# Split keys copied inside SBUF by sixteen transfers instead of through DRAM

## The chip, the cores and the metric

The kernel runs on one core of a Trainium2 chip. The metric is device time in microseconds of one execution; the median of several executions is compared. One execution was also recorded by the hardware profiler; all rows below are of it.

## What is computed

The input is `x` of shape (8, 512, 128): eight sequences of 512 tokens with 128 channels. Three steps follow, each on a layernorm of the running `x`:

```python
x = x + 0.5 * ffn(layernorm(x))          # routed to one of 8 experts, capacity 512 tokens each
x = x + attn(layernorm(x))
x = x + 0.5 * ffn(layernorm(x))

# attn, 16 heads of 8 channels, blocks of 64 queries:
qkv = x @ w_qkv
local  = softmax(q . k of the 64 keys around each query) @ v     # window -32 .. +31
global = softmax(q . every 64th key) @ v
attn = (local + global) @ w_out + b_out
```

The ffn sends each token to the expert of its largest gate, multiplies the expert's output by the gate, and drops tokens beyond the capacity.

## The kernel before

The eight sequences are pipelined. A round works on several sequences at once, each in another stage: x (load), p (first statistics), a (first ffn), b (keys, queries, values, and the maxima of the logits), c (the attention proper), d, e (second ffn), f (its rest and the store). Stage b runs in eight of the rounds; the texts below call these rounds 1 to 8. Each engine has its own list of instructions for a round, written out by hand in `body` of that engine, and takes them in order; semaphores join the engines. SP issues all transfers, from one queue, in the order of its own `body`: `stack`, `store`, `load`, `place_max`.

The local logits are matmuls in 16-bit floats. Queries and keys are split into high and low parts, and the three products that matter are stacked as rows: `STACK` = 48 rows for a pair of heads (2 heads x 8 channels x 3 terms), then 64 rows for the mask and 2 rows for the maxima. `ks[pb]` holds the keys in this form, with 8 pairs and two variants `v` (shifted by 64 keys) side by side in each row; `qx[pb]` holds the queries. `q3` and `k3` hold the parts as they come out of the engines, 128 channels on 128 partitions with 3 terms each. So 16 partitions x 3 terms of `k3` have to become 48 partitions of `ks`, for each pair and variant.

Before the change this goes through DRAM. In `stack` SP waits for the low part of the queries (VectorE, L1174), stores `q3` to `q_dram` (L372), waits for the low part of the keys (L1176), stores `k3` to `k_dram` (L375), waits for the first store, issues two loads of the query rows (L379), waits for the second store, and issues two loads of the key rows (L384). TensorE waits for both sets of rows ahead of the first logits of stage b (`logits(r, "b", 0)`, the matmul at L678). Its list has two sets of experts of stage a and the bias of stage e ahead of that, and the experts of stage e right behind it. VectorE takes the maxima of these logits (L1212) after the sum at L1124. ScalarE may write `q3` and `k3` of the next round (`higher_parts`) once the stores of this one are done.

After `stack`, SP stores a result (L407, from round 4 on) and loads an `x` (L365, until round 5); in round 1 it also loads the constant rows of the second buffer. Then `place_max` writes the maxima to DRAM (L395) and back into rows of `qx` (L399), twice per round.

## Time and profile before

| | us |
|---|---|
| median of 3 runs | 446.53 (446.38 to 449.09) |
| the profiled execution | 447.0 |
| its span, first to last instruction | 444.8 |
| outside the span | 2.2 |

In that span TensorE's matmuls are busy for 356.5 us, VectorE for 336.5, ScalarE for 249.0, GpSimd for 175.2; the DMA engines move 26.75 MB. The time of the profiled execution is the span and what lies around it. A busy share is a mean over the span; what sets the end is read from the chain of waits. In rows of the timeline a bracket at the end is the idle time of that engine just before the row, and what ended it.

### The profile page before, as it was taken

The page shows a single profiled execution, that of the slowest core. Times are in us where ns is not written, and L with a number is a line of the kernel's source. Part 1 is how long each engine was busy: PE and PEld are TensorE (multiplying, and loading weights), DVE is VectorE, ACT ScalarE, POOL GpSimd, SP SyncE. Part 2 cuts the span into 40 slices and gives each one's busy share as a digit, 9 for nine tenths or more (in the row PEclk, how much of TensorE's full clock was granted, in tenths as well). Part 3 has the DMA queues.
Part 4 walks back from the last instruction along what each step waited for, and adds up shares of the span by engine and source line. Part 5 has one row for each costly group of instructions (what it writes and reads, how often), then busy time and mean ns, then how long its engine had stood idle before and what let it go on. Part 6 is the DMA issues. An engine that isn't in the chain of part 4 may idle for free.

```text
span 444.8 us, 11629 instructions
## 1 busy us (share of the span) xinstructions
PE 356.5 (80%) x4419; PEld 241.3 (54%) x4419; DVE 336.5 (76%) x969; ACT 249.0 (56%) x600; POOL 175.2 (39%) x255
## 2 busy tenths in 40 slices
PE   0284786987797989989988898999999895899573
PEld 0222634764683568547654666466747574676320
DVE  6754678487968896889788978896699665966553
ACT  0332431773386549755875487657865792385223
POOL 4435032204122436244733464357245731033316
PEclk9996677899999989999999999999999996999859
DMA  5700495082019000910074005500540063000000
GB/s 168 167 29 0 125 155 123 6 175 33 3 53 158 2 3 5 181 50 3 4 152 78 4 4 134 75 3 3 136 72 4 4 149 59 4 4 26 0 25 24
DMA packets 26724, 26.75 MB, mean 60 GB/s; under 512 B 3885, under 2 KB 22381, under 8 KB 26669
## 3 DMA queue, kind: packets, MB, share of 16 engines
q1 hardware_dynamic: 26668, 26.01, 27.9%
q8 instruction: 35, 0.57, 0.6%
q14 instruction: 21, 0.16, 0.1%
HBM read 17.09 MB, written 8.91 MB: 58 GB/s over the span
## 4 chain that ended last, share of the span: by engine, by line
PE 37%; DVE 26%; DMA 21%; ACT 7%; issue 5%; POOL 1%; SPq 1%; DVEq 0%; POOLq 0%; ACTq 0%
DMA ks<-k_parts 14%; DVE xn L1063 7%; PE bank_S L678 7%; DMA k_parts<-k 5%; ACT scaled L863 5%; DVE rmax L1212 4%; PE bank_T L570 4%; PE bank_Y L623 4%; PE bank_Y L614 3%; PE bank_O L697 3%; PE bank_Y L616 3%; PE bank_Y L615 3%; PE bank_T L560 2%; DVE st L1033 2%; PE bank_T L602 2%
## 5 line engine op out<-in xcount | busy, mean ns | idle before, releaser
L863 ACT ACTIVATE scaled<-bank_Y,gms 128x128 f32<-128x128 f32 x336 | 94.0, 378 | 76.7 <-PE bank_Y L616 75.9
L678 PE MATMUL bank_S<-qx,ks 114*128 114x128 f16 (+1 forms) x1024 | 76.3, 225 | 19.4 <-DMA ks<-k_parts 12.2
L1212 DVE TRANSPOSE_TENSOR_REDUCE rmax<-bank_S 128x32 f32<-128x1024 f32 x64 | 77.4, 1228 | 7.8 <-PE bank_S L678 7.8
L678 PEld LDWEIGHTS bank_S<-qx,ks 114*128 114x128 f16 (+1 forms) x1024 | 64.6, 101 | 33.0 <-DMA ks<-k_parts 16.6
L878 ACT ACTIVATE pr<-bank_S 128x1024 f32<-128x1024 f32 x64 | 65.0, 1030 | 18.6 <-PE bank_S L678 17.9
L476 POOL TENSOR_TENSOR twos<-scaled 128x256 f32<-128x256 f32 x32 | 24.3, 760 | 98.1 <-ACT scaled L863 98.1
L462 POOL TENSOR_TENSOR rstd<-ve,mhalf 128x4 f32<-128x4 f32 x24 | 24.5, 1020 | 91.1 <-DVE ve L1041 91.1
L614 PE MATMUL bank_Y<-we_hi,xt_lo 128*128 128x512 f16 x128 | 51.9, 406 | 7.1 <-DVE odd L1141 3.1
L615 PE MATMUL bank_Y<-we_hi,xt_hi 128*128 128x512 f16 x128 | 51.6, 403 | 0.0
L616 PE MATMUL bank_Y<-we_lo,xt_hi 128*128 128x512 f16 x128 | 51.3, 401 | 0.0
L1063 DVE TENSOR_SCALAR xn<-x,mv,rstd 128x128 f32<-128x128 f32 x96 | 46.2, 572 | 5.5 <-POOL rstd L462 5.5
L560 PE MATMUL bank_T<-cst,xn 128*128 128x128 f32 x96 | 21.5, 319 | 23.0 <-DVE xn L1063 12.1
L492 POOL TENSOR_TENSOR fours<-scaled 128x512 f32<-128x512 f32 x20 | 25.7, 1284 | 33.7 <-ACT scaled L863 33.7
L697 PE MATMUL bank_O<-pr,va 128*9 128x64 f32 x2048 | 37.4, 219 | 0.0
L614 PEld LDWEIGHTS bank_Y<-we_hi,xt_lo 128*128 128x128 f16 x128 | 13.1, 102 | 41.8 <-issue 27.9
L697 PEld LDWEIGHTS bank_O<-pr,va 128*9 128x9 f32 x2048 | 29.0, 90 | 7.8 <-issue 3.6
L1141 DVE SCALAR_TENSOR_TENSOR acc<-bank_Y,gms,acc 128x128 f32<-128x128 f32 x64 | 21.9, 343 | 10.9 <-PE bank_Y L616 10.0
L560 PEld LDWEIGHTS bank_T<-cst,xn 128*128 128x128 f32 x96 | 12.6, 152 | 29.5 <-DVE onesb L1027 10.1
L1075 DVE TENSOR_REDUCE lmax<-bank_T 128x4 f32<-128x32 f32 (+1 forms) x11 | 2.3, 207 | 31.8 <-PE bank_T L570 31.8
L1033 DVE BATCH_NORM_STATS2 st<-x 128x6 f32<-128x128 f32 x96 | 20.7, 277 | 3.5 <-POOL x L482 2.0
L931 ACT ACTIVATE osb<-bank_O 128x512 f32<-128x512 f32 x32 | 19.3, 602 | 6.9 <-PE bank_O L697 6.9
L570 PEld LDWEIGHTS bank_T<-wg_s,xt 128*128 128x128 f32 x128 | 18.3, 218 | 8.6 <-issue 4.4
(117 smaller groups left out, 687.9 us busy)
## 6 DMA issues: line engine op xcount, KB each, us to landing
ks<-k_parts SPq DMA_DIRECT2D x16, 384.0 KB, 7.8
k_parts<-k SPq DMA_DIRECT2D x8, 432.0 KB, 2.9
q_parts<-q SPq DMA_DIRECT2D x8, 384.0 KB, 2.4
qx<-q_parts SPq DMA_DIRECT2D x16, 192.0 KB
ks<-in_k_rows SPq DMA_DIRECT2D x2, 1056.0 KB
qx<-in_q_rows SPq DMA_DIRECT2D x2, 1056.0 KB
x<-in_x SPq DMA_DIRECT2D x8, 256.0 KB, 5.3
out<-y SPq DMA_DIRECT2D x8, 256.0 KB, 4.3
```

Of the source, the lines that this page charges most:

```text
L560: last = nc.tensor.transpose(T[:, t * P:(t + 1) * P], xn[f][:, t, :], ident)
L570: last = nc.tensor.matmul(T[:, at:at + E], xt[f][:, t * P:(t + 1) * P], wg_s[:, :], start=True, stop=True, skip_group_check=True)
L614: nc.tensor.matmul(out, lo, we_hi[:, cols], start=True, stop=False, skip_group_check=True)
L615: nc.tensor.matmul(out, hi, we_hi[:, cols], start=False, stop=False, skip_group_check=True)
L616: nc.tensor.matmul(out, hi, we_lo[:, cols], start=False, stop=True, skip_group_check=True).then_inc(full[f"Y{n}"], 1)
L678: last = nc.tensor.matmul(bank[s][:, c * P:(c + 1) * P], ks[pb][0:rows, c, n % 2, (n // 2) * P:(n // 2 + 1) * P], qx[pb][0:rows, c, :, n * ...
L697: last = nc.tensor.matmul(O[32 * c:32 * c + VW, j * P + (n % 2) * W:j * P + (n % 2 + 1) * W], va[pb][:, n, h, :], pr[n % 2][:, h, :], star ...
L863: last = nc.scalar.activation(scaled[f][:, t % 2, slot, :], bank[n][:, (e - first) * P:(e - first + 1) * P], ACT.Copy, scale=gms[:, t, f, ...
L878: nc.scalar.activation(pr[n % 2][:, :, :].rearrange("p h w -> p (h w)"), bank[s][:, :], ACT.Exp).then_inc(read[s], 1)
L1033: last = nc.vector.bn_stats(st[f][:, t, :], src[:, t, :])
L1063: nc.vector.tensor_scalar(xn[f][:, t, :], src[:, t, :], mv[f][:, t, 0:1], rstd[f][:, t:t + 1], ALU.subtract, ALU.mult)\
L1212: nc.vector.tensor_reduce(rmax[:, n // 4, :, n % 4, :], bank[s][:, :].rearrange("p (h v q) -> p h v q", v=2, q=32), AX.X, ALU.max, apply_t ...
```

## The change

SP no longer stores `k3` to DRAM. As soon as the low part of the keys is there it issues sixteen transfers, one for each variant and pair, that copy 16 partitions of `k3` (3 terms, 512 keys) into 48 rows of `ks`, from SBUF to SBUF. The wait for the queries in DRAM and the two loads of the query rows come behind them. The semaphore `k_stacked` now counts 16 transfers (`STACKED` = 2 x 8 x 16 = 256). Ahead of the store of a result and the load of an `x` SP waits for all sixteen. ScalarE's `higher_parts` waits for the stack of the round before instead of the store.

```diff
+STACKED = 2 * PAIRS * 16
...
-        k_dram = nc.dram_tensor("k_parts", (P, TERMS, KEYS), F16).ap()
...
-        signal("k_in_dram", 16)
-        signal("k_stacked", 2 * 16)
+        signal("k_stacked", STACKED)
...
                 sp.wait_ge(sems["k_lo_ready"], r.nth("k_lo_ready", 1, "b"))
                 sp.nop(nofuse=True)
-                sp.dma_start(k_dram, k3[:, :, :]).then_inc(sems["k_in_dram"], 16)
+                for v in range(2):
+                    for c in range(PAIRS):
+                        sp.dma_start(ks[pb][0:STACK, c, v, :], k3[2 * DH * c:2 * DH * (c + 1), :, v * W:v * W + SEQ])\
+                            .then_inc(sems["k_stacked"], 16)
                 sp.wait_ge(sems["q_in_dram"], r.nth("q_in_dram", 16, "b"))
                 sp.nop(nofuse=True)
                 for j in range(2):
                     sp.dma_start(qx[pb][24 * j:24 * j + 24, :, j, :], q_dram.rearrange("(c j d) t w -> j (d t) c w", c=PAIRS, j=2)[j])\
                         .then_inc(sems["q_spread"], 16)
-                sp.wait_ge(sems["k_in_dram"], r.nth("k_in_dram", 16, "b"))
-                sp.nop(nofuse=True)
-                for v in range(2):
-                    sp.dma_start(ks[pb][0:STACK, :, v, :], k_dram.rearrange("(c jd) t w -> (jd t) c w", c=PAIRS)[:, :, v * W:v * W + SEQ])\
-                        .then_inc(sems["k_stacked"], 16)
...
+                if "b" in r.stages and ("f" in r.stages or "x" in r.stages):
+                    sp.wait_ge(sems["k_stacked"], r.nth("k_stacked", STACKED, "b"))
+                    sp.nop(nofuse=True)
                 if "f" in r.stages:
                     store(r)
...
-                    pe.wait_ge(sems["k_stacked"], r.nth("k_stacked", 2 * 16, "b"))
+                    pe.wait_ge(sems["k_stacked"], r.nth("k_stacked", STACKED, "b"))
...
-                    act.wait_ge(sems["k_in_dram"], r.last("k_in_dram", "b"))
+                    act.wait_ge(sems["k_stacked"], r.last("k_stacked", "b"))
```

## Rows read from the trace of the kernel before

**Rows 1.** The page, shares of the chain that ended last, by line.
```profile
DMA ks<-k_parts 14%; DVE xn L1063 7%; PE bank_S L678 7%; DMA k_parts<-k 5%; ACT scaled L863 5%; DVE rmax L1212 4%; PE bank_T L570 4%; PE bank_Y L623 4%; PE bank_Y L614 3%; PE bank_O L697 3%; PE bank_Y L616 3%; PE bank_Y L615 3%; PE bank_T L560 2%; DVE st L1033 2%; PE bank_T L602 2%
```

**Rows 2.** The chain of round 6: start us, us, what.
```profile
271.30 2.90 DMA k_parts<-k
...
274.61 8.90 DMA ks<-k_parts
```

**Rows 3.** Timeline, TensorE's first logits of stage b, rounds 1 to 8: start, us.
```profile
62.58 1.07 PE L678 MATMUL bank_S<-qx,ks 112*128 112x128 f16 x16 [0.36 <-DMA ks<-k_parts]
...
103.08 1.07 PE L678 MATMUL bank_S<-qx,ks 112*128 112x128 f16 x16 [2.67 <-DMA ks<-k_parts]
...
144.70 1.07 PE L678 MATMUL bank_S<-qx,ks 112*128 112x128 f16 x16 [2.42 <-DMA ks<-k_parts]
...
191.60 1.07 PE L678 MATMUL bank_S<-qx,ks 112*128 112x128 f16 x16 [1.53 <-DMA ks<-k_parts]
...
237.79 1.07 PE L678 MATMUL bank_S<-qx,ks 112*128 112x128 f16 x16 [0.92 <-DMA ks<-k_parts]
...
283.55 1.07 PE L678 MATMUL bank_S<-qx,ks 112*128 112x128 f16 x16 [0.50 <-DMA ks<-k_parts]
...
327.86 1.07 PE L678 MATMUL bank_S<-qx,ks 112*128 112x128 f16 x16
...
370.93 1.89 PE L678 MATMUL bank_S<-qx,ks 112*128 112x128 f16 x16 [3.85 <-DMA ks<-k_parts]
```

**Rows 4.** Timeline, SP's issue of the key store, rounds 1 to 8: start, us.
```profile
49.56 0.34 SPq L375 DMA_DIRECT2D k_parts<-k  x1
...
90.34 0.33 SPq L375 DMA_DIRECT2D k_parts<-k  x1
...
132.09 0.33 SPq L375 DMA_DIRECT2D k_parts<-k  x1
...
178.32 0.33 SPq L375 DMA_DIRECT2D k_parts<-k  x1
...
225.11 0.34 SPq L375 DMA_DIRECT2D k_parts<-k  x1
...
271.30 0.34 SPq L375 DMA_DIRECT2D k_parts<-k  x1
...
315.58 0.33 SPq L375 DMA_DIRECT2D k_parts<-k  x1
...
359.37 0.33 SPq L375 DMA_DIRECT2D k_parts<-k  x1
```

**Rows 5.** SP's issues by line (ns min/median/max), and one pair from the timeline.
```profile
L384 SPq DMA_DIRECT2D ks<-k_parts x16: 307/386/472, 52.5 to 363.1; - x16
...
L395 SPq DMA_DIRECT2D max_parts<-nmax x16: 562/576/639, 72.2 to 389.6; - x16
...
L399 SPq DMA_DIRECT2D qx<-max_parts x32: 598/598/702, 75.9 to 392.1; - x32
...
253.35 1.25 SPq L399 DMA_DIRECT2D qx<-max_parts  x2
```

**Rows 6.** Timeline, SP's issues of both loads in round 3: start, us.
```profile
134.05 0.74 SPq L379 DMA_DIRECT2D qx<-q_parts  x2
136.72 0.82 SPq L384 DMA_DIRECT2D ks<-k_parts  x2
```

**Rows 7.** DMA rate from 136.70 to 145.00 us, 40 slices of 0.21 us.
```profile
GB/s 118 94 49 5 44 39 79 94 183 355 390 212 148 123 143 138 153 138 128 148 143 153 143 133 133 153 136 138 146 131 131 118 143 138 163 180 158 96 0 0
```

**Rows 8.** Stretches: length, busy PE, PEld, DVE, ACT, POOL, clock, DMA share, GB/s.
```profile
102.00:103.00 1.00, 0.00 (x0) 0.00 (x0) 0.00 (x0) 0.00 (x0) 0.90 (x2) 1.00 0.26 59
...
368.00:369.00 1.00, 0.00 (x0) 0.00 (x0) 0.52 (x1) 0.31 (x1) 0.00 (x0) 0.67 1.15 149
```

**Rows 9.** Timeline, VectorE's first maxima of rounds 2 and 6: start, us.
```profile
103.73 2.38 DVE L1212 TRANSPOSE_TENSOR_REDUCE rmax<-bank_S 128x32 f32<-128x1024 f32 x2 [2.26 <-PE bank_S L678]
...
284.56 2.37 DVE L1212 TRANSPOSE_TENSOR_REDUCE rmax<-bank_S 128x32 f32<-128x1024 f32 x2
```

## The prediction, made before the change was run

> **What bounds the kernel now.** I read the page's chain of waits first. No engine is busy all the time there; the largest single item of the chain is a transfer, the load of the split keys from DRAM into the stacked rows [rows 1]. The chain of one steady round shows how it sits there: VectorE writes the low part of the keys, SP issues the store to DRAM, 2.90 us later that has landed, SP issues the loads, and 8.90 us after the first of these two issues TensorE starts the first logits of stage b [rows 2]. So 12.25 us lie between the issue of the store and TensorE's start (283.55 - 271.30).
>
> A chain shows what came last, not by how much. For that I took the first matmul after the wait in each of the eight rounds; the bracket is what TensorE stood idle [rows 3], and the issue of the key store in the same round is the zero of the clock [rows 4]. Call **T** the time from that issue to the matmuls, and R the point at which TensorE would have been ready (T less the bracket):
>
> round 1: T 13.02, idle 0.36, R 12.66
> round 2: 12.74, 2.67, 10.07
> round 3: 12.61, 2.42, 10.19
> round 4: 13.28, 1.53, 11.75
> round 5: 12.68, 0.92, 11.76
> round 6: 12.25, 0.50, 11.75
> round 7: 12.28, none, 12.28
> round 8: 11.56, 3.85, 7.71
>
> The brackets add up to 12.25 us. That is the most that a faster path for the keys can give; a path that takes longer than T has no such limit, and every round pays. The question is therefore one number: the new T.
>
> **The change, part by part.**
>
> *Removed:* the store of 432 KB and the wait for it, 2.9 us of the chain [rows 2]; and two issues of loads. All in front of the loads that remain.
>
> *Added:* sixteen issues on SP's queue, 48 KB each, one behind the other. Their price isn't in the trace, since no transfer there goes from SBUF to SBUF, so I bound it by the issues that are [rows 4, 5]. They fall in two groups. Where both sides of the transfer are counted alike in the code (L375: 128 rows of 1728 on both sides [rows 4]; L384: 48 by 8 by 512 on both) one issue takes 0.33 to 0.39 us. Where they are counted differently (L395: 128 rows of 32 into 16 by 8 by 32; L399: 8 by 256 into one row with 8 by 256) it takes 0.576 and 0.598, though these are the smallest transfers of the kernel. Size doesn't order these rows, form does. The new transfer writes 48 rows of 512 and reads 16 partitions by 3 terms by 512: counted differently, and nearest to L395. Two such issues in a row take 1.25 us, which is 2 x 0.598 and a gap of 0.05; so the spacing is 0.626 (L395) to 0.648 (L399). I take 0.64. Sixteen: 10.24 us. Bounds: 0.60 at the low end (L395 at its fastest, 0.562, with a smaller gap), 0.65 at the high end; if form didn't matter, 0.43 (0.386 + 0.05).
>
> *The data of these transfers* costs nothing beside that. One transfer is 48 rows of 1 KB, three for each of 16 DMA engines. In round 3 the load of the keys ran with little before it: from its start at 136.72 [rows 6] the rate of the DMA engines, once settled, stays between 118 and 180 GB/s until the bytes end [rows 7], with the load of x in the last part of it. At 140 GB/s 48 KB are 0.35 us, at the lowest 0.42. Both are less than 0.64, so the issue sets the pace and covers the data. The source was DRAM there; if SBUF as the source made one transfer take 0.9 us, the cover would be gone, T would be 18.1 us and the time 484; no row points that way, so it gets 0.02 and no place in the range.
>
> *Moved:* the two issues of the query rows stood ahead of the wait for the key store. They now stand behind the sixteen. Their own wait, for the queries in DRAM, ended long before. In round 3 they were issued at 134.05 [rows 6], and the rate of the DMA engines fell to 5 GB/s in the fourth slice after 136.7 (a slice is 0.21 us), so their bytes ended near 137.3 [rows 7]: 3.25 us after issue. With 0.4 us until the semaphore is seen (my estimate, from the few tenths between the end of the bytes near 144.5 in that row and TensorE's start at 144.70) it is 3.65.
>
> *Sum:* new T = 10.24 + 0.05 + 3.65 = 13.94 us. The queries, not the keys, land last: the last key transfer is issued at 9.6.
>
> *The wait for the stack ahead of store and load.* Queued behind it on SP: the store of the result, the load of x, then the maxima, which come over 20 us after the key store in the steady rounds. Store and load go out a few microseconds later than now; x is read one round later, and the result's buffer is written again only late in the round. I cost it at nothing. It also takes these two transfers out of the way of the stack, a gain that T has already, since in round 3 the queries had landed before the load of x was issued.
>
> *ScalarE's wait* moves from the key store to the stack of the round before, a whole round old: nothing.
>
> *Where the lateness goes.* New T less old T, by round: 0.92, 1.20, 1.33, 0.66, 1.26, 1.69, 1.66, 2.38; together 11.1 us. Not all reaches the end. In round 2 VectorE stood idle for 2.26 us ahead of the first maxima, so all of it does; in round 6 it comes to them without a wait, one microsecond after the matmuls start [rows 9], and with the first eight of these done after half of their 1.07 us some 0.5 us are swallowed there; but the chain of that round runs from the matmuls through the experts to ScalarE, which has no such slack. I take 0.85 of the sum: 9.4 us.
>
> Span 444.8 + 9.4 = 454.2; with the 2.2 us around the span (447.0 - 444.8) the profiled execution would be 456.4. The profiled one is 0.5 above the median of the runs, so the median: 446.5 + 9.4, say **456.0**.
>
> **A rule that speaks against this.** The Trainium skill (DMA: Bandwidth & Descriptors, "Issuing engines are not separate DMA queues") says the sequencer's time to start a DMA is usually small beside the DMA itself. By that rule the sixteen issues would hide under their data and the first rival below would come about. The rows disagree for this form: 0.58 to 0.60 us of issue against 0.35 to 0.42 us of data for 48 KB.
>
> **Rivals.**
>
> *1. The form doesn't matter (faster).* Place: SP's queue between the key store's issue and the query rows'. Price: 16 x 0.43 + 0.05 + 3.65 = 10.6 us. Then rounds 1 to 6 get their bracket back as far as R allows: 0.36 + 2.1 + 2.0 + 1.53 + 0.92 + 0.50, and round 8 gets 1.0; 8.4 x 0.85 = 7 us faster, **439.5**. It decides from a T of about 12.5, which is a spacing of 0.55. For it: the two kinds that are counted alike cost this [rows 4, 5], and every round has more of them. Against it: both kinds that are counted differently do not. The Trainium skill (SBUF — State Buffer, "Door 1: The DMA port swizzle") measures 104 GB/s for a transfer on 16 partitions; that would make 48 KB 0.47 us, T 11.2 and this rival 441, and under 0.64 it changes nothing.
>
> *2. Dear, but swallowed.* T is as forecast, and the round takes it up: rounds 5 to 7 lose nothing because VectorE is the bound there, rounds 1 to 4 lose half (2.05), round 8 all (2.38): 4.4 us, **451**, and less if more is swallowed. For it: [rows 9]. Against it: the chain goes through the transfer in every round [rows 2].
>
> *3. TensorE's clock falls too.* In round 8 TensorE stands still from 367.08, and in the slice from 368 the granted clock falls towards the lower of its levels (0.67 as the mean of 2.4 and 1.2 GHz parts); in round 2, after 2.67 us of idle, it is still 1.00 [rows 8]. With 1.2 us more idle in rounds 2 and 3 it may fall there. The 16 matmuls then take 1.89 instead of 1.07 (the work of 370.93 against that of 103.08 [rows 3]), and what follows scales alike for some 3 us: 2 us a round, **460**.
>
> **How the numbers follow.** Forecast 0.62; rival 1 0.15; rival 2 0.12; rival 3 0.09; data slower than issue 0.02. Around the forecast: a spacing of 0.60 makes T 13.3, 5.1 us more than now (451.5); a spacing of 0.65, a landing of 3.85 and full pass-through make it 14 us more (460.5). The range takes in rival 2 with what swallows more, and rival 3, and leaves out rival 1 and the slow data: **447 to 462**. The measurement can tell about 1% (4.5 us) from no change. Faster by over 1% is rival 1 but for its edge, 0.14; within 1% is most of rival 2 and that edge, 0.12; slower is the rest, 0.74.
>
> **What would show it.** SP's queue after the change: sixteen issues some 0.6 us apart (right), or 0.4 (rival 1). The releaser of the first logits of stage b: the query rows, not the keys. T near 14 us in all rounds, idle brackets on TensorE of 1.7 to 6 us. The rate of the DMA engines during the sixteen: near 80 GB/s; at 118 or more the pace is the data's. If T is right and the time isn't, the pass-through is the step that failed. I am wrong altogether if the issue is cheap between two SBUF tensors.

## The result, and the profile after

The changed kernel takes **482.72 us**, the median of four runs (480.01 to 483.63), against 446.45 us for the kernel before in the same set of runs (444.98 to 449.09): a ratio of 1.0781 [1.0735, 1.0826], slower by 36 us. The forecast was 456.0 with a range from 447 to 462. The sign came out as forecast; the size did not, by more than 26 us, and the time lies outside the range.

The profiled execution took 480.01 us with a span of 477.6 us, 32.8 us more than before (444.8). It is the fastest of the four runs, so the medians lie somewhat further apart; these 32.8 us are what the trace has to explain. Where a median and its ratio do not fit together, as in e6 below, the median is of all runs and the ratio leaves out those in a slower state of the chip.

The page's chain of waits after the change, shares by line; it answers to [rows 1]. The transfer through DRAM has gone from the top, and SP's queue itself has taken its place:

```profile
SPq L376 14%; DVE xn L1063 8%; PE bank_S L678 7%; ACT scaled L863 4%; PE bank_Y L614 4%; PE bank_Y L623 3%; PE bank_Y L615 3%; PE bank_T L570 3%; PE bank_Y L616 3%; PE bank_O L697 3%; DMA ks<-k 3%; DVE rmax L1212 3%; PE bank_T L706 2%; DVE st L1033 2%; PE bank_T L560 2%
```

"SPq" is SP busy with starting transfers. The end of the chain in round 6 shows it at its place (start, us, what); it answers to [rows 2]. Ahead of these lines stand fifteen issues of L376 one behind the other, from 293.17 on:

```profile
302.19 0.59 SPq L376
302.78 0.04 issue
302.82 3.31 DMA ks<-k
306.13 2.10 issue
308.24 1.86 PE bank_S L678 x16
```

The last key transfer is issued at 302.82 and has landed at 306.13. TensorE starts 2.10 us after that (2.8 to 3.5 us in the other rounds), and for these the chain has no name ("issue"): it is the query rows that are still on the way, as the bracket of round 8 below says.

SP's sixteen issues in the eight rounds, start and length of the group; they answer to [rows 4]:

```profile
48.99 10.28 SPq L376 DMA_DIRECT2D ks<-k  x16
...
93.27 11.18 SPq L376 DMA_DIRECT2D ks<-k  x16
...
139.24 10.96 SPq L376 DMA_DIRECT2D ks<-k  x16
...
190.72 11.04 SPq L376 DMA_DIRECT2D ks<-k  x16
...
241.98 10.79 SPq L376 DMA_DIRECT2D ks<-k  x16
...
293.17 10.25 SPq L376 DMA_DIRECT2D ks<-k  x16
...
341.70 11.33 SPq L376 DMA_DIRECT2D ks<-k  x16
...
388.55 11.19 SPq L376 DMA_DIRECT2D ks<-k  x16
```

TensorE's first logits of stage b in the same rounds, with the time that it stood idle in brackets; they answer to [rows 3]:

```profile
63.66 1.05 PE L678 MATMUL bank_S<-qx,ks 112*128 112x128 f16 x16 [2.60 <-issue]
...
109.53 1.86 PE L678 MATMUL bank_S<-qx,ks 112*128 112x128 f16 x16 [6.19 <-issue]
...
155.09 1.86 PE L678 MATMUL bank_S<-qx,ks 112*128 112x128 f16 x16 [5.38 <-issue]
...
206.30 1.86 PE L678 MATMUL bank_S<-qx,ks 112*128 112x128 f16 x16 [3.82 <-issue]
...
257.44 1.87 PE L678 MATMUL bank_S<-qx,ks 112*128 112x128 f16 x16 [3.69 <-issue]
...
308.24 1.86 PE L678 MATMUL bank_S<-qx,ks 112*128 112x128 f16 x16 [3.30 <-issue]
...
357.43 1.05 PE L678 MATMUL bank_S<-qx,ks 112*128 112x128 f16 x16 [3.57 <-issue]
...
404.20 1.86 PE L678 MATMUL bank_S<-qx,ks 112*128 112x128 f16 x16 [7.56 <-DMA qx<-q_parts]
```

Start of the matmuls less start of the first issue is T, and T less the bracket is R, as before:

| round | T before | T after | later by | idle after | R before | R after | the 16 matmuls, before and after |
|---|---|---|---|---|---|---|---|
| 1 | 13.02 | 14.67 | 1.65 | 2.60 | 12.66 | 12.07 | 1.07, 1.05 |
| 2 | 12.74 | 16.26 | 3.52 | 6.19 | 10.07 | 10.07 | 1.07, 1.86 |
| 3 | 12.61 | 15.85 | 3.24 | 5.38 | 10.19 | 10.47 | 1.07, 1.86 |
| 4 | 13.28 | 15.58 | 2.30 | 3.82 | 11.75 | 11.76 | 1.07, 1.86 |
| 5 | 12.68 | 15.46 | 2.78 | 3.69 | 11.76 | 11.77 | 1.07, 1.87 |
| 6 | 12.25 | 15.07 | 2.82 | 3.30 | 11.75 | 11.77 | 1.07, 1.86 |
| 7 | 12.28 | 15.73 | 3.45 | 3.57 | 12.28 | 12.16 | 1.07, 1.05 |
| 8 | 11.56 | 15.65 | 4.09 | 7.56 | 7.71 | 8.09 | 1.89, 1.86 |

Two things are to be read from it. R, the point at which TensorE would be ready, is within 0.6 us of where it was in every round, so nothing ahead of this wait got slower and the added time is idle time. And the sixteen matmuls now run at the lower clock in five rounds (2 to 6) where they ran at the higher one before. The column "later by" adds up to 23.85 us; that leaves 32.8 - 23.85 = 9 us for something else, which e1 below places.

Stretches of the changed kernel, columns as in [rows 8] (length, busy PE, PEld, DVE, ACT, POOL, granted clock, DMA share, GB/s): the time of the sixteen issues in round 6, then the start of the logits there; the start of the logits in round 7:

```profile
295.00:303.00 8.00, 7.11 (x108) 3.96 (x105) 7.13 (x16) 6.51 (x17) 2.98 (x4) 1.00 0.43 78
...
307.00:308.00 1.00, 0.00 (x0) 0.00 (x0) 0.00 (x0) 0.00 (x0) 0.87 (x2) 0.98 0.80 229
308.00:309.00 1.00, 0.77 (x8) 0.80 (x9) 0.00 (x0) 0.00 (x0) 0.04 (x1) 0.50 0.14 40
309.00:310.00 1.00, 1.00 (x12) 1.00 (x10) 0.72 (x1) 0.00 (x0) 0.00 (x0) 0.50 0.00 0
310.00:311.00 1.00, 1.00 (x4) 0.34 (x3) 1.00 (x2) 0.00 (x0) 0.00 (x0) 0.50 0.00 0
311.00:312.00 1.00, 1.00 (x5) 0.46 (x4) 0.66 (x1) 0.53 (x3) 0.00 (x0) 0.81 0.00 0
...
357.43:358.43 1.00, 1.00 (x17) 1.00 (x18) 0.35 (x1) 0.00 (x0) 0.00 (x0) 1.00 0.01 3
```

While the keys are on the way the DMA engines move 78 GB/s at a share of 0.43. They are not the limit. In round 6 TensorE has stood still since 304.94, and the clock is at the lower level (0.50 of 2.4 GHz, 1.2 GHz) when its matmuls begin; only in the slice from 311 does it return. In round 7 it stays at the higher level.

SP's issues of both kinds, ns as min, median and max; they answer to [rows 5]:

```profile
L376 SPq DMA_DIRECT2D ks<-k x128: 577/595/1662, 49.0 to 399.2; - x128
...
L381 SPq DMA_DIRECT2D qx<-q_parts x16: 378/442/507, 59.4 to 400.4; - x16
```

VectorE's first maxima of round 6, which came without a wait before [rows 9]:

```profile
309.28 2.38 DVE L1212 TRANSPOSE_TENSOR_REDUCE rmax<-bank_S 128x32 f32<-128x1024 f32 x2 [2.76 <-PE bank_S L678]
```

### The profile page after: what moved, and what is told of

Its sections match the earlier page's. It is cut to its first block, busy times and chain, and to the rows that moved or that the text cites. A ratio compares the mean times of both kernels' runs of the same rounds, so it can differ in the third digit from the quotient of the medians.

```text
span 477.6 us, 11733 instructions
## 1 busy us (share of the span) xinstructions
PE 363.1 (76%) x4419; PEld 245.9 (51%) x4419; DVE 337.5 (71%) x969; ACT 249.1 (52%) x600; POOL 175.2 (37%) x255
## 4 chain that ended last, share of the span: by engine, by line
PE 38%; DVE 25%; SPq 15%; issue 9%; ACT 7%; DMA 5%; POOL 1%; DVEq 0%; POOLq 0%; ACTq 0%
SPq L376 14%; DVE xn L1063 8%; PE bank_S L678 7%; ACT scaled L863 4%; PE bank_Y L614 4%; PE bank_Y L623 3%; PE bank_Y L615 3%; PE bank_T L570 3%; PE bank_Y L616 3%; PE bank_O L697 3%; DMA ks<-k 3%; DVE rmax L1212 3%; PE bank_T L706 2%; DVE st L1033 2%; PE bank_T L560 2%
## 5 line engine op out<-in xcount | busy, mean ns | idle before, releaser
L678 PE MATMUL bank_S<-qx,ks 114*128 114x128 f16 (+1 forms) x1024 | 80.4, 233 | 43.6 <-issue 31.2
L678 PEld LDWEIGHTS bank_S<-qx,ks 114*128 114x128 f16 (+1 forms) x1024 | 68.5, 105 | 57.0 <-issue 43.2
L476 POOL TENSOR_TENSOR twos<-scaled 128x256 f32<-128x256 f32 x32 | 24.4, 761 | 128.0 <-ACT scaled L863 128.0
L614 PE MATMUL bank_Y<-we_hi,xt_lo 128*128 128x512 f16 x128 | 54.3, 424 | 6.2 <-DVE odd L1141 2.9
L615 PE MATMUL bank_Y<-we_hi,xt_hi 128*128 128x512 f16 x128 | 53.8, 420 | 0.0
L616 PE MATMUL bank_Y<-we_lo,xt_hi 128*128 128x512 f16 x128 | 53.1, 415 | 0.0
L1063 DVE TENSOR_SCALAR xn<-x,mv,rstd 128x128 f32<-128x128 f32 x96 | 47.2, 585 | 5.5 <-POOL rstd L462 5.5
L1141 DVE SCALAR_TENSOR_TENSOR acc<-bank_Y,gms,acc 128x128 f32<-128x128 f32 x64 | 22.0, 344 | 19.6 <-PE bank_Y L616 18.8
L616 PEld LDWEIGHTS bank_Y<-we_lo,xt_hi 128*128 128x128 f16 x128 | 13.6, 106 | 18.7 <-issue 6.2
```

What stands on the lines that cost most here:

```text
L614: nc.tensor.matmul(out, lo, we_hi[:, cols], start=True, stop=False, skip_group_check=True)
L615: nc.tensor.matmul(out, hi, we_hi[:, cols], start=False, stop=False, skip_group_check=True)
L616: nc.tensor.matmul(out, hi, we_lo[:, cols], start=False, stop=True, skip_group_check=True).then_inc(full[f"Y{n}"], 1)
L678: last = nc.tensor.matmul(bank[s][:, c * P:(c + 1) * P], ks[pb][0:rows, c, n % 2, (n // 2) * P:(n // 2 + 1) * P], qx[pb][0:rows, c, :, n * ...
L1063: nc.vector.tensor_scalar(xn[f][:, t, :], src[:, t, :], mv[f][:, t, 0:1], rstd[f][:, t:t + 1], ALU.subtract, ALU.mult)\
```

## The experiments

Every ratio stands against the kernel before, run on the same chip.

**The clock (e1).** Matmuls into the bank that the first logits overwrite, ahead of TensorE's wait. They keep TensorE at work while it waits and leave the path of the keys as it is.

```diff
                 if n == 0 and stage == "b":
+                    warm(r, s, use, 14, 14)
                     pe.wait_ge(sems["k_stacked"], r.nth("k_stacked", STACKED, "b"))
```

> The changed kernel with fourteen matmuls of 512 columns put ahead of TensorE's wait for the stack, into the bank that the logits then overwrite; 14 x 0.216 us are 3.0 us of work inside idle stretches of 2.6 to 7.6 us. Theory (of the 32.8 us that the span grew, 23.9 are lateness of the stack, and about 9 come from the lower clock behind the longer idle stretch in rounds 2 to 6, about 1.8 a round): T stays at 15 to 16 us, the 16 matmuls of rounds 2 to 6 take 1.07 instead of 1.86 us, and the time falls by 7 to 10 us, to about 474. Rival (the chain loses its time to lateness alone and the clock costs nothing): the matmuls are quick, and the time stays within 3 us of the changed kernel's 482.7.

472.38 us, ratio 1.0537 [1.0445, 1.0628], some 10 us less than the changed kernel. T is even a little longer (15.17, 16.30, 15.78, 15.97, 15.53, 16.20, 15.69 and 15.73 us, together 126.4 against 124.3). Round 6, from the timeline of TensorE:

```profile
304.68 1.05 PE L679 MATMUL bank_S<-qx,ks 112*128 112x128 f16 x16 [1.42 <-issue]
```

In rounds 3 to 6 the sixteen matmuls take 1.05 us again; in round 2, with 3.20 us of idle left behind the added matmuls, and in round 8, with 4.53, they still take 1.86. What is left obeys a simple sum: T is 126.4 - 100.4 = 26.0 us longer than before over the eight rounds, and the span 471.5 - 444.8 = 26.7 us.

The rows place the other 9 us of the changed kernel too. They lie outside T, between the start of these matmuls and SP's first issue for the keys of the next round (in round 8, the end of the span). Longer than before by, in us:

| stretch behind the matmuls of round | 1 | 2 | 3 | 4 | 5 | 6 | 7 | 8 |
|---|---|---|---|---|---|---|---|---|
| changed kernel | 1.85 | 0.70 | 2.01 | 2.17 | 2.22 | 1.43 | -0.39 | -0.47 |
| e1 | 2.56 | 0.27 | -0.26 | -0.03 | -0.03 | -0.02 | -0.40 | -1.59 |

(Ahead of round 1 it is -0.57 and 0.25.) In rounds 3 to 6, where e1 keeps the clock up, the stretch is as before; in the changed kernel it is 7.83 us longer in these four. So the clock is worth some 8 us, and behind rounds 4 to 6 lateness goes through to the end in full. The 1.85 us behind round 1 are no matter of these matmuls, which take 1.05 there. In that round the constant rows of the second buffer and the load of an `x` stand behind the stack on SP's queue, so they start later too, and the maxima come behind them. SP's issues before (first three lines) and after:

```profile
53.38 0.41 SPq L411 DMA_DIRECT2D ks<-in_k_rows  x1
72.24 0.64 SPq L395 DMA_DIRECT2D max_parts<-nmax  x1
75.92 1.35 SPq L399 DMA_DIRECT2D qx<-max_parts  x2
...
60.35 0.38 SPq L408 DMA_DIRECT2D ks<-in_k_rows  x1
73.30 0.58 SPq L392 DMA_DIRECT2D max_parts<-nmax  x1
77.89 1.41 SPq L396 DMA_DIRECT2D qx<-max_parts  x2
```

The store of the maxima (L395, L392) is followed by their load after 3.68 us before and after 4.59 us now (in e1 5.72). No run moves the constant rows alone, so their part is argued, not shown.

**Where the sixteen issues get their price (e2, e11, e13, e10).** The prediction bounded the issue by form: sides that the code counts differently. If that were the cause, a transfer counted alike on both sides would be cheap between two SBUF tensors too. e2 takes one pair and one term at a time, with both windows: 24 transfers.

```diff
-                for v in range(2):
-                    for c in range(PAIRS):
-                        sp.dma_start(ks[pb][0:STACK, c, v, :], k3[2 * DH * c:2 * DH * (c + 1), :, v * W:v * W + SEQ])\
-                            .then_inc(sems["k_stacked"], 16)
+                for c in range(PAIRS):
+                    for t in range(TERMS):
+                        s = k3[2 * DH * c:2 * DH * (c + 1), t, 0:SEQ]
+                        both = bass.AP(s.tensor, s.offset, [s.ap[0], [W, 2], [1, SEQ]])
+                        sp.dma_start(ks[pb][t:STACK:TERMS, c, :, :], both).then_inc(sems["k_stacked"], 16)
```

> The sixteen transfers become twenty-four, one for each pair and term, with both windows in one transfer; both sides are then counted alike (16 partitions by 2 by 512; the destination steps three partitions). Theory of the prediction (an issue is dear because its two sides are counted differently): 0.43 us an issue, 24 x 0.43 = 10.3 us, T as in the changed kernel, time 478 to 486. Rival (an issue between two SBUF tensors is dear whatever its form): 0.64 us an issue, 15.4 us, T about 5 us longer, eight rounds of that on the path, time 515 to 527.

522.78 us, ratio 1.1661 [1.1508, 1.1814]. e11 is e2 with neighbouring partitions as the target instead of every third; the terms of the keys then stand in another order than those of the queries, so that other products are summed.

```diff
-                        sp.dma_start(ks[pb][t:STACK:TERMS, c, :, :], both).then_inc(sems["k_stacked"], 16)
+                        sp.dma_start(ks[pb][2 * DH * t:2 * DH * (t + 1), c, :, :], both).then_inc(sems["k_stacked"], 16)
```

> The twenty-four transfers of e2_alike, but into sixteen neighbouring partitions instead of every third; the terms then stand in another order than those of the queries, so this kernel's logits are not the reference's. Theory (two SBUF sides make an issue dear, not the form): 0.60 to 0.64 us an issue, T 20 to 21.5, time 516 to 527 as for e2_alike. Rival (the step of three partitions made e2_alike's issues dear): 0.43 us, T 15 to 16, time 476 to 486.

522.74 us, ratio 1.1698 [1.1597, 1.1799]. e13 leaves nothing that could be counted in two ways: one pair, one term, one window, 16 rows of 512 on both sides, 48 transfers.

```diff
                     for c in range(PAIRS):
-                        sp.dma_start(ks[pb][0:STACK, c, v, :], k3[2 * DH * c:2 * DH * (c + 1), :, v * W:v * W + SEQ])\
-                            .then_inc(sems["k_stacked"], 16)
+                        for t in range(TERMS):
+                            sp.dma_start(ks[pb][t:STACK:TERMS, c, v, :], k3[2 * DH * c:2 * DH * (c + 1), t, v * W:v * W + SEQ])\
+                                .then_inc(sems["k_stacked"], 16)
```

> Forty-eight transfers a round instead of sixteen, each for one pair, one term and one window: 16 partitions with one row of 512 on either side, so that nothing is left that could be counted differently on the two sides (in e2 the two windows lie side by side in the stacked rows and might be taken as one row of 1024 there). Theory (an issue between two SBUF tensors is dear in whatever form): 0.58 to 0.60 us each, 48 x 0.64 = 30.7 us, the first logits of stage b some 35 us after the first issue, 19.8 us later than after the change in each of eight rounds: about 482.7 + 158 = 640 us. Rival (the form was what counted, and e2 was not alike after all): 0.33 to 0.42 us each as for the alike forms with DRAM, 48 x 0.42 = 20.2 us, the logits after 25 us: about 482.7 + 75 = 558 us.

640.65 us beside 447.22 of the kernel before (one run each). And e10 goes the other way: the kernel before with its two loads from DRAM cut into sixteen of 48 rows of 512, the size of the change's transfers, alike on both sides, DRAM on one.

```diff
                 for v in range(2):
-                    sp.dma_start(ks[pb][0:STACK, :, v, :], k_dram.rearrange("(c jd) t w -> (jd t) c w", c=PAIRS)[:, :, v * W:v * W + SEQ])\
-                        .then_inc(sems["k_stacked"], 16)
+                    for c in range(PAIRS):
+                        sp.dma_start(ks[pb][0:STACK, c, v, :], k_dram.rearrange("(c jd) t w -> (jd t) c w", c=PAIRS)[:, c, v * W:v * W + SEQ])\
+                            .then_inc(sems["k_stacked"], 16)
```

> The kernel before, with its two loads of the stacked keys from DRAM cut into sixteen of 48 rows by 512, counted alike on both sides. Theory (an issue is dear only when both sides are in SBUF or the sides are counted differently): 0.34 to 0.43 us an issue, sixteen in 5.5 to 6.9 us, less than the data takes, T 12 to 13.5, time 443 to 451. Rival (sixteen issues in a row cost 0.64 us each whatever they join): 10.2 us of issue behind the store's 2.9, T about 16, time 475 or more.

449.95 us, ratio 1.007 [1.0028, 1.0112]. The key issues of these kernels on SP, ns as min, median and max. e2 (32 KB each):

```profile
L378 SPq DMA_DIRECT2D ks<-k x192: 584/593/1643, 48.7 to 439.0; - x192
```

e11 (32 KB each):

```profile
L378 SPq DMA_DIRECT2D ks<-k x192: 585/593/1593, 49.5 to 442.2; - x192
```

e13 (16 KB each), and its group of one round:

```profile
L377 SPq DMA_DIRECT2D ks<-k x384: 507/589/1890, 50.0 to 559.9; - x192
...
320.82 30.98 SPq L377 DMA_DIRECT2D ks<-k  x48
```

e10 (48 KB each):

```profile
L385 SPq DMA_DIRECT2D ks<-k_parts x128: 311/422/1814, 53.4 to 372.2; - x128
```

Between two SBUF tensors one issue takes 0.589, 0.593 or 0.595 us, with 16, 32 or 48 KB, alike or not, with neighbouring partitions or not: 30.98 us for 48 are 0.645 each, the same spacing as in the changed kernel. From DRAM the same 48 KB take 0.422, at the least 0.311. So neither the bytes nor the way the two sides are counted set this price; for these rows the source does, dear from SBUF and cheap from DRAM. But it doesn't take SBUF on both sides. e6 below stores one window of `k3` to DRAM (384 KB):

```profile
L376 SPq DMA_DIRECT2D k_parts<-k x8: 574/575/637, 48.5 to 355.9; - x8
```

That is 0.575 us with DRAM on one side, and the two such stores of e7 take 0.614 at the median, where the kernel before stores all of `q3`, also 384 KB, in 0.345 and all of `k3` in 0.334. What the dear ones share, with the store of the maxima too (0.576 [rows 5]), is an SBUF source of which each partition gives only a part of its row. Whether that or the second SBUF side is the cause between two SBUF tensors stays open, since no run copies whole rows from SBUF to SBUF; and L399, with its source in DRAM and 0.598 us, needs a reason of its own. Sixteen transfers as such are not what is dear: with DRAM as the source they cost 0.7%.

**What the query rows wait for (e3, e4).** Are they late because the store and load behind them take the DMA engines, or by themselves? e3 holds store and load until the query rows have landed.

```diff
                     sp.wait_ge(sems["k_stacked"], r.nth("k_stacked", STACKED, "b"))
                     sp.nop(nofuse=True)
+                    sp.wait_ge(sems["q_spread"], r.nth("q_spread", 2 * 16, "b"))
+                    sp.nop(nofuse=True)
```

> The changed kernel, with SP waiting for the query rows too before it issues the store and the load. The query rows take 4.3 to 5.0 us from their first issue to TensorE's start, where 3.65 were predicted. Theory A (the store and the load, issued while the query rows are on their way, hold them up by about 0.9 us): from the issue of the query rows to the matmuls 3.6 to 3.8 us, time lower by 5 to 9 us, near 476. Theory B (the query rows need this long by themselves): 4.3 to 5.0 us as before and the time within 3 us of 482.7.

481.74 us, ratio 1.0745 [1.0656, 1.0835]: no change, so store and load are not what makes them late. (The last keys are still ahead of them; no run takes those away.) This kernel shows their landing without the two. Round 6, SP's issues, and the rate of the DMA engines from 306 to 314 us in 40 slices of 0.2 us (an answer to [rows 6, 7]):

```profile
307.32 0.94 SPq L381 DMA_DIRECT2D qx<-q_parts  x2
312.06 0.40 SPq L404 DMA_DIRECT2D out<-y  x1
...
GB/s 108 87 36 97 92 57 92 87 67 51 113 72 82 82 159 241 241 195 256 195 205 97 92 87 36 10 0 0 0 0 0 0 0 0 84 241 271 276 279 159
```

Issued at 307.32, the bytes end at about 311.1 (slice 26), 3.8 us later, and SP sees it and issues the store at 312.06, another 0.9 us later. Together 4.7. The last update of their semaphore is at 311.94 in this trace, so nearly all of the 0.9 lies ahead of it.

e4 issues the query rows behind the sixth key transfer instead of the sixteenth. Their own wait is long over there as well.

```diff
                     for c in range(PAIRS):
+                        if v == 0 and c == 6:
+                            sp.wait_ge(sems["q_in_dram"], r.nth("q_in_dram", 16, "b"))
+                            sp.nop(nofuse=True)
+                            for j in range(2):
+                                sp.dma_start(qx[pb][24 * j:24 * j + 24, :, j, :], q_dram.rearrange("(c j d) t w -> j (d t) c w", c=PAIRS, j=2)[j])\
+                                    .then_inc(sems["q_spread"], 16)
                         sp.dma_start(ks[pb][0:STACK, c, v, :], k3[2 * DH * c:2 * DH * (c + 1), :, v * W:v * W + SEQ])\
...
-                sp.wait_ge(sems["q_in_dram"], r.nth("q_in_dram", 16, "b"))
-                sp.nop(nofuse=True)
-                for j in range(2):
-                    sp.dma_start(qx[pb][24 * j:24 * j + 24, :, j, :], q_dram.rearrange("(c j d) t w -> j (d t) c w", c=PAIRS, j=2)[j])\
-                        .then_inc(sems["q_spread"], 16)
```

> The changed kernel, with the two issues of the query rows moved from behind the sixteenth transfer to behind the sixth, where the queries are in DRAM already. Theory (the query rows land last, and the keys' last transfer lands some 3.3 us after its issue at 9.7): T about 10.3 + 0.9 + 2.7 = 13.9 us instead of 15.5; 1.6 us in eight rounds and less idle time ahead of the clock: time 466 to 472. Rival (the keys' last transfer lands last anyway, or the query rows ahead of it hold it up): T stays at 15 or more, time 480 to 485.

460.62 us, ratio 1.0274 [1.0193, 1.0355], which is 22 us better than the changed kernel and below the 466 to 472 of the theory. The chain of round 6 now ends with the keys themselves:

```profile
291.11 3.03 DMA ks<-k
294.14 0.05 issue
294.19 1.07 PE bank_S L679 x16
```

The T of the eight rounds add up to 109.7 us, 14.6 less than after the change, and the span is 18.8 us less. The rest is the clock once more: with 1.73, 1.72 and 2.23 us of idle time in rounds 4 to 6 the sixteen matmuls take 1.07 there, and 1.89 only in rounds 2, 3 and 8. Between the last issue and the matmuls of round 6 lie 3.08 us (294.19 - 291.11), in the other rounds 2.2 to 2.3; all the rest of T, 10.92 of 14.00 us, is SP's seventeen issues ahead of the last and the gaps between them.

**The wait ahead of store and load (e9).** The kernel before with this wait alone:

```diff
+                if "b" in r.stages and ("f" in r.stages or "x" in r.stages):
+                    sp.wait_ge(sems["k_stacked"], r.nth("k_stacked", 2 * 16, "b"))
+                    sp.nop(nofuse=True)
                 if "f" in r.stages:
```

> The kernel before, with only the changed kernel's wait ahead of store and load: SP waits there until the stacked keys have landed. Theory (store and load have time to spare): T shorter by 0.2 to 0.6 us in rounds 2 to 5, where the load or the store ran beside the keys' load, nothing else: time 444 to 447. Rival (what is late on SP costs time later in the round): time 449 or more.

444.30 us, ratio 0.9953 [0.9919, 0.9986]. It costs nothing in all and gives half a per cent: T falls in seven of the eight rounds, in round 4 from 13.28 to 11.85, and rises in round 8 from 11.56 to 12.20.

**Other ways to a shorter T (e6, e7).** e6 sends the first window straight and the second through DRAM, the query rows behind the third transfer.

```diff
-                for v in range(2):
-                    for c in range(PAIRS):
+                sp.dma_start(k_dram, k3[:, :, W:W + SEQ]).then_inc(sems["k_in_dram"], 16)
+                for c in range(PAIRS):
+                    if c == 3:
...
+                        sp.dma_start(ks[pb][0:STACK, :, 1, :], k_dram.rearrange("(c jd) t w -> (jd t) c w", c=PAIRS))\
                             .then_inc(sems["k_stacked"], 16)
+                    sp.dma_start(ks[pb][0:STACK, c, 0, :], k3[2 * DH * c:2 * DH * (c + 1), :, 0:SEQ])\
+                        .then_inc(sems["k_stacked"], 16)
```

> Eight of the sixteen transfers stay inside SBUF (the first window of each pair); the second window goes through DRAM as before, in one store and one load, and the query rows are issued behind the third transfer. SP's issues: 0.6 for the store, 8 x 0.64, 0.93, 0.43, together 7.2 us. Theory (the sixteen issues are what makes T long; with half of them the transfers keep up): the last one lands near 10 us, T 9.5 to 10.5 instead of 12.5 in the kernel before, nearly all of its 12.25 us of idle time is gone, time 436 to 441. Rival (the data is the next limit, some 1.15 MB behind one another): T 12 to 13, time 445 to 450.

448.51 us, ratio 1.0005 [0.9965, 1.0045]: the rival, with T at 11.9 to 12.9 us. SP is through with its issues early, but now the engines are full. Round 6 from 268 to 281 us, 40 slices of 0.33 us, busy share of the DMA engines in tenths:

```profile
DMA  0999999984564587999999999999999976100000
```

e7 keeps the way through DRAM and lays both windows side by side there, so that a row of the load is 2 KB, not 1.

```diff
-                sp.dma_start(k_dram, k3[:, :, :]).then_inc(sems["k_in_dram"], 16)
+                for v in range(2):
+                    sp.dma_start(k_dram[:, :, v, :], k3[:, :, v * W:v * W + SEQ]).then_inc(sems["k_in_dram"], 16)
...
-                for v in range(2):
-                    sp.dma_start(ks[pb][0:STACK, :, v, :], k_dram.rearrange("(c jd) t w -> (jd t) c w", c=PAIRS)[:, :, v * W:v * W + SEQ])\
-                        .then_inc(sems["k_stacked"], 16)
+                sp.dma_start(ks[pb][0:STACK, :, :, :].rearrange("r c v w -> r c (v w)"),
+                             k_dram.rearrange("(c jd) t v w -> (jd t) c (v w)", c=PAIRS)).then_inc(sems["k_stacked"], 16)
```

> The kernel before, with both windows side by side in DRAM: two stores of 384 KB instead of one of 432, and one load of 384 rows of 2 KB instead of two of 384 rows of 1 KB. Theory (a row costs a DMA engine much the same at 1 and 2 KB, since the load of the keys ran at 118 to 145 GB/s on 16 engines and the constant rows of 2 KB at up to 229 on 11): the load takes 3 to 4.5 us instead of 6.6, the stores 1 us more, T 9.5 to 11, time 437 to 443. Rival (bytes set the pace): T 12.5 to 13.5, time 446 to 452.

455.59 us, ratio 1.021 [1.0165, 1.0256]: the rival again, with T at 13.0 to 14.3 us. Half as many rows of twice the size are no faster. The one load of 768 KB lands 8.6 us after its issue (median) where each of the two of 384 KB landed 7.8 us after its own, the second issued 0.4 us behind the first; and the store, with 768 KB instead of 432, takes 3.7 us instead of 2.9.

**Two queues (e8, e12).** If SP's string of issues is what the change loses on, half of it belongs on another engine. e8 gives the second window to GpSimd.

```diff
+            def second_window(r):
+
+                pool.wait_ge(sems["k_lo_ready"], r.nth("k_lo_ready", 1, "b"))
+                for c in range(PAIRS):
+                    nc.gpsimd.dma_start(ks[r.buf("b")][0:STACK, c, 1, :], k3[2 * DH * c:2 * DH * (c + 1), :, W:W + SEQ])\
+                        .then_inc(sems["k_stacked1"], 16)
...
-                for v in range(2):
+                for v in range(1):
...
+                if b:
+                    second_window(r)
+                if f:
                     combine_all(r, "f", 3)
```

> The changed kernel with its sixteen transfers split: the first window's eight stay with SP, the second window's eight are issued by GpSimd, which stands idle there. Theory (one queue's sixteen issues are the limit): SP issues the query rows at 5.2 us instead of 11, they land 4.5 us later, T 9.7 to 10.5 if GpSimd's eight take no more than 8 us, time 436 to 442. Rival (an issue on GpSimd is dear, or the data of both queues collides): T 12 or more, time 446 or more.

**438.75 us**, ratio 0.9834 [0.9797, 0.9872], faster than both kernels. The issues on both queues, ns as min, median and max, and the two groups of round 6:

```profile
L377 SPq DMA_DIRECT2D ks<-k x64: 579/597/1917, 49.1 to 355.4; - x64
...
L514 POOL DMA_DIRECT2D ks<-k x64: 502/529/707, 49.3 to 353.3; - x64
...
262.85 5.52 SPq L377 DMA_DIRECT2D ks<-k  x8
...
263.07 4.10 POOL L514 DMA_DIRECT2D ks<-k  x8 [2.07 <-DVE k L1189]
```

Both queues start within 0.22 us of each other, and T falls to between 10.73 and 12.23 us. In rounds 1 and 4 to 7 TensorE doesn't wait there at all, which is why T can't reach the 9.7 to 10.5 expected; 0.66 and 1.21 us are left in rounds 2 and 3, and 2.91 in round 8. The price is paid on GpSimd, 4.10 us of issuing in round 6, and a wait ahead of it:

```profile
POOL ks L514 <- DVE k L1189: 25.8, 8, 5.6
```

(25.8 us in eight rounds, the longest 5.6.) It costs the end nothing that I can see, since the chain of that round doesn't go through GpSimd.

e12 adds what had helped alone: the query rows behind SP's fifth key transfer, and matmuls against the lower clock in round 8.

```diff
+                        if c == 5:
+                            sp.wait_ge(sems["q_in_dram"], r.nth("q_in_dram", 16, "b"))
+                            sp.nop(nofuse=True)
+                            for j in range(2):
+                                sp.dma_start(qx[pb][24 * j:24 * j + 24, :, j, :], q_dram.rearrange("(c j d) t w -> j (d t) c w", c=PAIRS, j=2)[j])\
+                                    .then_inc(sems["q_spread"], 16)
...
+                    warm(r, s, use, 0, 10 if "x" not in r.stages and "a" not in r.stages else 0)
```

> The kernel with two queues, with the query rows issued behind SP's fifth transfer instead of its eighth, and ten matmuls of 512 columns ahead of the wait in round 8 alone. Theory (in rounds 2, 3 and 8 the query rows still land last, and in round 8 the clock falls behind the idle stretch): T 0.5 to 1 us shorter in these rounds, 1.8 us from the clock in round 8, time 434 to 437.5. Rival (GpSimd's eight transfers land last, so the query rows can come earlier without effect): only the clock's part, 436.5 to 439.

440.90 us, ratio 0.9885 [0.9808, 0.9961]: no better than e8, and above both forecasts. The clock stays up in round 8 (1.07 us for the sixteen), but the span is the same (436.5 against 436.6), and so is the sum of T (92.4): round 3 gains 1.1 us, round 2 loses 1.4, where TensorE now waits 2.03 us for the stacked keys. In both kernels the stretch from the last logits to the end is over 2 us longer than before; why stays open.

**All together.** The sum of T over the eight rounds against the span, in the order of the sum, with the rounds in which the sixteen matmuls take 1.86 us or more:

| kernel | sum of T | span | less the kernel before | rounds at the lower clock |
|---|---|---|---|---|
| e8 | 92.4 | 436.6 | -8.0, -8.2 | 8 |
| e12 | 92.4 | 436.5 | -8.0, -8.3 | none |
| e9 | 96.7 | 441.5 | -3.7, -3.3 | 8 |
| e6 | 99.0 | 442.2 | -1.4, -2.6 | 8 |
| before | 100.4 | 444.8 | | 8 |
| e10 | 101.1 | 448.5 | 0.6, 3.7 | 2, 8 |
| e7 | 107.7 | 455.1 | 7.3, 10.3 | 8 |
| e4 | 109.7 | 458.8 | 9.3, 14.0 | 2, 3, 8 |
| after | 124.3 | 477.6 | 23.9, 32.8 | 2 to 6, 8 |
| e3 | 124.9 | 480.3 | 24.4, 35.5 | 2 to 6, 8 |
| e1 | 126.4 | 471.5 | 26.0, 26.7 | 2, 8 |

T goes through to the span: in e1, e6, e8, e9 and e12 the two differences agree to about 1 us. The rest in the others is not one price for each round. Behind rounds 4 to 6 the stretch up to the next keys is 1.4 to 2.2 us longer than before in the two kernels with the lower clock there, and within 0.03 us of before in the others of the table. Behind round 1 it is longer by 4.4 us in e3, 2.6 in e1, 1.9 after the change, 1.8 in e10 and 1.5 in e4, and shorter by 0.9 in e8.

## Why the prediction was right in its sign and wrong in its size

**What bounds the kernel: right.** That every microsecond of T beyond R is lost is borne out by the table of R and by e1, where behind rounds 3 to 7 nothing of it is made up beyond 0.4 us.

**The price of one issue: the number was right, the reason for it was not.** 0.64 us of spacing was forecast, 0.04 of gap and 0.595 at the median were measured. The reason given, sides counted differently, fell with e2, e11 and e13: the issue costs the same alike. So it was in part luck that the number held. The rows of before held no transfer between two SBUF tensors and could not tell these reasons apart, which should have stood there.

**Sixteen of them: a little too low.** 10.24 us was taken, with a median spacing for each. Only rounds 1 and 6 come out so (10.28 and 10.25). In the others single issues take longer, as in round 7, from the chain:

```profile
346.27 1.66 SPq L376
```

On average the query rows are issued 10.98 us after the first key, not 10.29: 0.69 us a round. The source of the long ones stays open; e13 has them up to 1.89, and in e10 an issue with DRAM on one side reaches 1.81.

**The landing of the query rows: the term that was mis-sized first.** 3.65 was taken; from issue to matmuls it is 4.28 to 4.98 us in the eight rounds, 4.56 on average, 0.91 more. The step that failed is the reading of one slice at 5 GB/s as the end of the query bytes, with 0.4 us for the rest. In the kernel before nothing ever waits for the query rows, so no wait showed their landing; but its trace holds the updates of the semaphore `q_spread`, and in round 3 the last came 4.13 us after the issue, in the other rounds 5.39 to 6.30. So 0.48 of the 0.91 is that reading; where the rest comes from stays open. e3 shows the two parts: 3.8 us until the bytes end and 0.9 until it is seen. What fills the 0.9 is open.

Together 0.69 + 0.91 = 1.60 us a round: T is 15.53 on average, not 13.94, and the lateness 23.85 us, not 11.1. That the query rows would land last was right, as round 8's releaser and e4 show; e4 is what that place in the queue costs, with the clock.

**Pass-through: 0.85 was too low.** e1 gives 26.7 / 26.0, all of it, though with more behind round 1 and less at the end. The half microsecond that VectorE was to swallow in round 6 did not come about: it waits 2.76 us for the logits now. Nor was there such slack for less: e8 and e9 show that T made shorter goes through as well.

**The clock: seen, and left out of the sum.** It stood as a rival with a chance of 0.09, for rounds 2 and 3. It came about in five rounds; in e4, where T is 13.7 on average and so near the forecast, only rounds 2 and 3 were added to round 8, and the span is 14.0 us longer, not 9.4. e1 puts it at some 8 of the 32.8 us. A rival that follows from the forecast's own quantity (a longer T means a longer idle bracket) should not have stood beside it as a case of its own but in its sum and in the upper end of the range. Length of idle alone doesn't order the rounds: it fell in round 6 after 3.30 us and not in round 7 after 3.57.

**The two data steps: right.** 80 GB/s was forecast for the stretch of the sixteen, 78 measured at a share of 0.43; the issue sets the pace. The rule of the Trainium skill (DMA: Bandwidth & Descriptors, "Issuing engines are not separate DMA queues") that starting transfers from several engines saves only the time on the sequencer agrees with e8, where it is just this time that goes, sixteen in 10.25 us becoming eight in 5.52 beside eight in 4.10; its remark that this time is usually small beside the transfer doesn't carry over to this string: the sixteen of 48 KB held SP for 10.25 us, with the DMA engines busy to a share of 0.43.

**Store and load behind the stack: right for the wait, but a term is missing.** The wait alone loses nothing in all; e9 even shows a small gain. That in round 1 the constant rows too stand behind the sixteen issues, and the maxima behind them, is in no term of the prediction; the stretch behind that round is 1.85 us longer. ScalarE's wait, now for the stack of the round before, is not among the waits of its engine after the change.

**The rivals.** A cheap issue (439.5) was excluded by the first rows of the trace after. Swallowed lateness (451) was not seen. Slow data was not seen.

So the 32.8 us are 23.85 us of lateness, of which 12.75 had not been counted, and 9 us outside T: 7.8 behind rounds 3 to 6, which e1 shows to be the clock, 1.85 behind round 1, and smaller ones that add up to -0.7.

## What to carry to other kernels

Count what a change puts in line on one queue: a store and two loads that take 12 us but three issues were replaced by sixteen issues that take 10 us before the last transfer can even start, and only with two queues did leaving out DRAM pay (e8). Before moving an issue behind others, find out who waits for it: moving the query rows to the front again gave back 22 of the 36 us. And when a forecast makes an engine idle longer, work out what its clock does in every round, as a part of the sum.

## What the runs showed of the hardware that was not expected

- SP takes 0.589 to 0.597 us (median) to start one transfer between two SBUF tensors, for 16, 32 and 48 KB and for every form tried; GpSimd takes 0.529 for the one of 48 KB. From DRAM into the same 48 partitions SP takes 0.422 at the median and 0.311 at the least.
- A store of one window of `k3` to DRAM takes SP 0.575 us to start (e6), one of all of `q3`, with as many bytes, 0.345 (before).
- In most rounds one or another of the sixteen takes up to 1.66 us, in e8 1.92.
- The landing of 384 KB of query rows from DRAM was seen 0.9 us after the last byte moved (e3, round 6).
- Rows of 2 KB in place of 1 KB made the load of 768 KB into 48 partitions no faster: 8.6 us in one load (e7), 7.8 us each for two halves issued 0.4 us apart (before).
